# Layer 2's bias through PSUM by ScalarE for one half of a group, and one normalisation of four on GpSimd

**Profiler page.** The page is one execution under the profiler, slowest core; times in us unless marked ns, Lnnn a source line. Parts: engine busy times, 40 slices in busy tenths (PEclk is TensorE's granted clock), DMA queues, the critical chain, the costliest instruction groups (busy, mean ns, idle before and its releaser), DMA issues.

```text
span 2688.5 us, 54276 instructions
## 1 busy us (share of the span) xinstructions
PE 2433.9 (91%) x14252; PEld 2012.4 (75%) x14252; DVE 2367.3 (88%) x5422; ACT 1785.8 (66%) x3948; POOL 1814.1 (67%) x1630
## 2 busy tenths in 40 slices
PE   0239999999999999999999999889999999999997
PEld 0028888888887878888888888677777777777775
DVE  4939999999998889999999999879999999999998
ACT  0029989989898889899998998634444444444443
POOL 2757777777776667777777777666666666666664
PEclk9969999999999999999999999999999999999999
DMA  5335666666666766666666566454444444444442
GB/s 86 92 103 181 186 185 186 188 181 184 188 185 174 169 172 186 183 183 191 181 185 185 184 189 183 145 143 139 136 138 135 137 136 134 133 131 130 122 116 58
DMA packets 231419, 419.78 MB, mean 156 GB/s; under 512 B 48884, under 2 KB 153460, under 8 KB 231004
## 3 DMA queue, kind: packets, MB, share of 16 engines
q1 hardware_dynamic: 176588, 315.35, 34.5%
q0 software_dynamic: 51200, 94.10, 18.5%
q10 hardware_dynamic: 3584, 9.83, 1.3%
HBM read 248.41 MB, written 181.85 MB: 160 GB/s over the span
## 4 chain that ended last, share of the span: by engine, by line
PE 32%; issue 28%; DVE 20%; ACT 10%; DMA 4%; POOL 3%; DVEq 2%; SPq 0%; ACTq 0%; POOLq 0%
PE psum L1035 10%; PE psum L1051 10%; DVE st_d L868 5%; ACT work L591 4%; PE psum L1019 3%; DVE st_e L985 3%; ACT xt_hi L575 3%; POOL onehot L459 3%; DVE work L908 2%; PE psum L1062 2%; DMA trow<-typ_slots 2%; PE psum L1045 2%; DVE work L895 2%; ACT work L574 2%; PE psum L1073 2%
## 5 line engine op out<-in xcount | busy, mean ns | idle before, releaser
L487 POOL TENSOR_TENSOR xt_lo<-work,xt_hi 128x512 fp32r<-128x512 f32 x392 | 502.0, 1300 | 303.2 <-ACT xt_hi L575 303.2
L908 DVE SCALAR_TENSOR_TENSOR work<-work,psum 128x1024 f32<-128x1024 f32 x400 | 486.3, 1216 | 10.9 <-issue 10.8
L914 DVE TENSOR_REDUCE work<-work 128x256 f32<-128x1024 f32 x400 | 486.3, 1216 | 7.0
L1051 PE MATMUL psum<-root_lo,ht_hi 128*128 128x256 f32 x1568 | 436.0, 278 | 0.0
L1051 PE MATMUL psum<-root_hi,ht_hi 128*128 128x256 f32 x1568 | 436.0, 278 | 0.0
L1051 PE MATMUL psum<-root_hi,ht_lo 128*128 128x256 f32 x1568 | 435.9, 278 | 0.0
L591 ACT ACTIVATE work<-work,nb_d,rs_d 128x256 f32<-128x256 f32 (+1 forms) x784 | 410.2, 614 | 1.3 <-DVE nb_d L887 1.3
L1155 PE MATMUL psum<-root_sb,work 128*128 128x256 f32 x1600 | 380.3, 381 | 0.8 <-ACT work L666 0.8
L474 POOL DMA_INDIRECT work<-agg,slot_ix x200 | 204.3, 1021 | 195.3 <-DVE work L959 186.0
L857 DVE TENSOR_TENSOR work<-psum,work 128x512 f32<-128x512 f32 x392 | 270.0, 689 | 67.0 <-PE psum L1051 41.3
L847 DVE SCALAR_TENSOR_TENSOR ht_lo<-psum,ht_hi 128x512 fp32r<-128x512 f32 x392 | 267.8, 683 | 56.5 <-ACT ht_hi L563 47.0
(11 more groups left out here) (124 smaller groups left out, 5339.0 us busy)
## 6 DMA issues: line engine op xcount, KB each, us to landing
work<-in_x SPq DMA_DIRECT2D x195, 512.0 KB, 5.8
out_y<-work SPq DMA_DIRECT2D x195, 512.0 KB
src_rows<-work SPq DMA_DIRECT2D x200, 128.0 KB, 4.0
agg<-work SPq DMA_DIRECT2D x200, 128.0 KB
work<-src_rows SPq DMA_DIRECT2D x200, 128.0 KB, 2.1
work<-agg SPq DMA_DIRECT2D x200, 128.0 KB, 2.0
trow<-typ_slots ACTq DMA_DIRECT2D x31, 240.0 KB, 3.0
work<-in_x,src_sb POOLq DMA_INDIRECT x200, 5.6
```

What stands on the lines that cost most here:

```text
L487: nc.gpsimd.tensor_tensor(xt_lo[:, b, k, 0:4 * m], xt[:, k, 0:4 * m], xt_hi[:, b, k, 0:4 * m].bitcast(F32), ALU.subtract).then_inc(xt_spli ...
L908: nc.vector.scalar_tensor_tensor(out_ap, four, scalar, w_ap, op, ALU.mult).then_inc(e.prod, 1)
L914: nc.vector.tensor_reduce(msg[:, b, :].rearrange("p (b o) -> p o b", o=4), prod[:, b, :].rearrange("p (o b i) -> p o b i", o=4, i=4), AX.X ...
L1051: last = nc.tensor.matmul(psum[0:m, ZB, a * D:(a + 1) * D], part[:, j, t * m:(t + 1) * m], root[:, j, :], start=False, stop=(a == 1 and j ...
```

**Timings so far.**

| quantity | value |
|---|---|
| time, median of 3 runs | 2679.16 us (2675.87 to 2681.4) |
| profiled execution, its own time | 2690.3 us |
| span of the profiled execution | 2688.5 us |
| mean granted TensorE clock | 0.984 of full |
| TensorE busy | 2433.9 us (91%) |
| VectorE busy | 2367.3 us (88%) |
| ScalarE busy | 1785.8 us (66%) |
| GpSimd busy | 1814.1 us (67%) |

**Computes.**

```python
def rgcn_layer(x, src, dst, edge_type, W, root, bias):
    xj = x[src]
    out0 = x @ root + bias
    def body(out, inputs):
        r, Wr = inputs
        mask = (edge_type == r).astype(x.dtype)
        s = segment_sum(xj * mask[:, None], dst, num_segments=N)
        cnt = segment_sum(mask, dst, num_segments=N)
        h = s / maximum(cnt, 1.0)[:, None]
        out = out + einsum('nbi,bio->nbo', h.reshape(N, 64, 4), Wr).reshape(N, d)
        return (out, None)
    ...
h = relu(rgcn_layer(x, src, dst, edge_type_16, W1, root1, bias1))
z = rgcn_layer(h, src, dst, edge_type_16, W2, root2, bias2)
return layernorm(x + z, axis=-1)
```

**Patch.** One of the two bias matmuls of a group, that of the first half (q = 0), is left out for every group but the very first; instead ScalarE copies the bias, broadcast in SBUF beforehand, into both halves of ZB, and the 12 matmuls accumulate onto it. That copy stands in ScalarE's step between the second ReLU and the copy of the aggregate, and the second of layer 1's two bias writes moves from ahead of the standard deviation to behind the copies of x. Of the four normalisations of a group the last goes to GpSimd, as a multiply-and-add with two scalars per partition, ahead of the two subtractions in its step; the store of y and VectorE's next reciprocal wait for its semaphore too. The remaining bias matmuls read one 256-wide row twice.

```diff
@@ sync @@
             def y_store(g, m=P):
                 sp.wait_ge(y_done, g.times(1, 1))
+                sp.wait_ge(y_last, g.times(1, 1))
                 sp.dma_start(group(y, g.n) if m == P else tail(y), zg[0:m, g.at % 2]).then_inc(y_out[g.at % 2], 16)
...
@@ gpsimd @@
+            def normalise_last(g, m=P):
+                pool.wait_ge(nb_done, g.times(1, 1))
+                nc.gpsimd.tensor_scalar(zg[0:m, g.at % 2, 3, :], zg[0:m, g.at % 2, 3, :], rs_d[0:m, 3:4],
+                                        nb_d[0:m, 3:4], ALU.mult, ALU.add).then_inc(y_last, 1)
...
             for k in range(NCH):
+                if k <= NG:
+                    normalise_last(Idx(k), size(Idx(k)))
                 if k + 3 <= NG:
                     low_x(Idx(k + 3), 0, size(Idx(k + 3)))
                     low_x(Idx(k + 3), 1, size(Idx(k + 3)))
...
@@ scalar @@
+            def seed_z(g, m=P):
+                act.wait_ge(z_added, g.times(2))
+                nc.scalar.copy(psum[0:m, ZB, :].rearrange("p (a d) -> p a d", a=2),
+                               b2_seed[0:m, :].unsqueeze(1).broadcast_to([m, 2, D])).then_inc(z_seeded, 1)
...
             def normalise(g, m=P):
                 act.wait_ge(nb_done, g.times(1, 1))
-                for t in range(4):
+                for t in range(3):
...
                 if not past(g1):
                     relu(g1, 1, size(g1))
+                if not past(g1):
+                    seed_z(g1, size(g1))
+                aggregate_copy(n)
                 if not past(g2):
                     seed(g2, 0, size(g2))
-                aggregate_copy(n)
-                if not past(g2):
-                    seed(g2, 1, size(g2))
                 if not past(n):
                     deviation(n, size(n))
                 if not past(g3):
                     xt_copy(g3, 0, size(g3))
                     xt_copy(g3, 1, size(g3))
+                if not past(g2):
+                    seed(g2, 1, size(g2))
                 if not past(n):
                     normalise(n, size(n))
...
@@ vector, scales @@
                     dve.wait_ge(y_done, g.n)
+                    dve.wait_ge(y_last, g.n)
...
@@ tensor @@
             def layer2(g, q, m=P):
                 pe.wait_ge(h_split, g.times(2, 2))
-                if g.at > 0 or q > 0:
-                    pe.wait_ge(z_added, g.times(2, q))
-                nc.tensor.matmul(psum[0:m, ZB, :], ones_r[:, 0:m], b2_rows[:, :, :].rearrange("p a d -> p (a d)"),
-                                 start=True, stop=False)
+                seeds = q == 0 and (g.i is not None or g.at > 0)
+                if seeds:
+                    pe.wait_ge(z_seeded, g.times(1))
+                else:
+                    if q > 0:
+                        pe.wait_ge(z_added, g.times(2, q))
+                    nc.tensor.matmul(psum[0:m, ZB, :].rearrange("p (a d) -> p a d", a=2), ones_r[:, 0:m],
+                                     b2_rows[:, :].unsqueeze(1).broadcast_to([P, 2, D]), start=True, stop=False)
```

More of the change, by code:

```diff
@@ L121, in program @@
         b1_cols = sb("b1_cols", [P, 2])
-        b2_rows = sb("b2_rows", [P, 2, D], F32R)
+        b2_seed = sb("b2_seed", [P, D])
+        b2_rows = sb("b2_rows", [P, D], F32R)
         ones_r = sb("ones_r", [P, G], F32R)
@@ L238, in program @@
                              "sd_done", "nb_done", "y_done"))
-        seeded = sem("seeded")
+        seeded, z_seeded, y_last = sem("seeded"), sem("z_seeded"), sem("y_last")
         stats_done, aggr_done, rs_done = sem("stats_done"), sem("aggr_done"), sem("rs_done")
@@ L260, in program @@
                                     "y"))
-        LD_CONST = 14 * 16
+        LD_CONST = 15 * 16
         def col(tensor, n):
@@ L290, in _ @@
                 sp.dma_start(dst_ap, src_ap).then_inc(ld_const, 16)
+            sp.dma_start(b2_seed[:, :], b2[1:2, :].broadcast_to([P, D])).then_inc(ld_const, 16)
             for j in range(2):
@@ L713, in _ @@
             nc.vector.memset(b1_rows[:, :].bitcast(F32), 0.0)
-            nc.vector.memset(b2_rows[:, :, :].bitcast(F32), 0.0)
+            nc.vector.memset(b2_rows[:, :].bitcast(F32), 0.0)
             nc.vector.memset(first_carry[0:1, :, :], 0.0)
@@ L824, in _ @@
             nc.vector.tensor_copy(b1_rows[0:2, :], bias_sel[:, 0:D])
-            nc.vector.tensor_copy(b2_rows[0:2, 0, :], bias_sel[:, D:2 * D])
-            nc.vector.tensor_copy(b2_rows[0:2, 1, :], bias_sel[:, D:2 * D])
+            nc.vector.tensor_copy(b2_rows[0:2, :], bias_sel[:, D:2 * D])
             nc.vector.tensor_copy(root1_hi[:, :, :], root1_sb[:, :, :])
@@ L1052, in layer2 @@
                                 psum[0:m, ZB, a * D:(a + 1) * D], part[:, j, t * m:(t + 1) * m], root[:, j, :],
-                                start=False, stop=(a == 1 and j == 1 and part is ht_hi and root is root2_hi))
+                                start=False, stop=(a == 1 and j == 1 and part is ht_hi and root is root2_hi),
+                                skip_group_check=seeds)
                 last.then_inc(z_done, 1)
```

**After the run.** New time over old: 1.0099, so slower.

The changed kernel takes 2705.78 us (median of 4 runs, 2702.07 to 2709.73) against 2680.14 us before in the same comparison: ratio 1.0099, 95% interval 1.008 to 1.0117. The forecast was 2640 us, in a range of 2616 to 2690. The profiled execution of the changed kernel took 2706.55 us; the one of before was 10 us above its median, so the two spans (2688.5 and 2704.7 us) lie closer together than the medians.

A forecast was written before the change was run, and what follows sets the result against it. The prediction took TensorE to bound the loop over 196 groups, with the other engines able to follow. A saving of about 0.2 us per group, 196 times, gave 39 us off and a forecast of 2640 us, range 2616 to 2690.

The forecast's parts named there:

- TensorE set the pace of the kernel before: Loop over 196 groups: TensorE sets the pace at 7.81 us per group, busy all 500 us from 1000 to 1500 us.
- The size of TensorE's saving: TensorE, per group: one of two bias matmuls goes, 0.23 us back to back, so 0.2 to 0.23 us come off.
- The price on ScalarE: ScalarE, per group: a copy replaces one normalisation, about 0.1 to 0.2 us more, below waits of 0.38 plus 0.40 us.
- VectorE was expected to follow: VectorE, per group: it can follow until its wait for TensorE, 0.22 us, is used up.
- GpSimd's normalisation was expected to fit: GpSimd, per group: the normalisation, 0.65 us, fits into 1.46 us of idle time ahead of the subtraction.
- The slow case: GpSimd: multiply-and-add costs 2.45 us, its loop becomes 8.8 us and the kernel about 2870 us; chance of slower 0.14.

**Why the prediction was wrong.**

**The main cause.** The kernel became slower because layer 1's second bias write was moved, in ScalarE's program order, from a place where ScalarE waited anyway to a place behind that wait, on a ring of dependences of ScalarE and VectorE. With this one write put back and the rest of the change kept, the kernel took 2650.42 us, 1.25% less than before (interval 1.1 to 1.4%), instead of 2705.78. With this move alone, made in the kernel before, it took 2792.16 us against 2683.81.

**The ring, read from the timelines.** It runs: standard deviation of group n on ScalarE; behind it in ScalarE's queue the copies of x, the normalisations and the first ReLU of the next group; then VectorE, which needs this ReLU for the low part of h, then makes statistics, the second low part, statistics again and the moments; and these release the next standard deviation. ScalarE in the kernel before (start, length, engine, line, tiles; in brackets the idle time before it and its releaser):

```profile
1200.69 0.60 ACT L563 ACTIVATE ht_hi<-psum 128x512 fp32r<-128x512 f32 x1
...
1203.33 0.69 ACT L580 ACTIVATE psum<-ones_r,b_cols 128x512 f32<-128x512 f32 x1
1204.39 0.30 ACT L585 ACTIVATE sd_d<-mv_d,eps_col 128x4 f32<-128x4 f32 x1 [0.36 <-DVE mv_d L879]
...
1206.49 2.10 ACT L591 ACTIVATE work<-work,nb_d,rs_d 128x256 f32<-128x256 f32 x4
1208.48 0.60 ACT L563 ACTIVATE ht_hi<-psum 128x512 fp32r<-128x512 f32 x1
```

and in the changed kernel, ScalarE and then VectorE:

```profile
1199.93 0.70 ACT L597 ACTIVATE psum<-ones_r,b_cols 128x512 f32<-128x512 f32 x1
1201.45 0.30 ACT L602 ACTIVATE sd_d<-mv_d,eps_col 128x4 f32<-128x4 f32 x1 [0.82 <-DVE mv_d L897]
...
1203.56 0.72 ACT L597 ACTIVATE psum<-ones_r,b_cols 128x512 f32<-128x512 f32 x1
1204.18 1.59 ACT L608 ACTIVATE work<-work,nb_d,rs_d 128x256 f32<-128x256 f32 x3
1205.66 0.60 ACT L580 ACTIVATE ht_hi<-psum 128x512 fp32r<-128x512 f32 x1
...
1209.35 0.30 ACT L602 ACTIVATE sd_d<-mv_d,eps_col 128x4 f32<-128x4 f32 x1 [0.81 <-DVE mv_d L897]
```

```profile
1199.67 0.67 DVE L865 SCALAR_TENSOR_TENSOR ht_lo<-psum,ht_hi 128x512 fp32r<-128x512 f32 x1
...
1206.29 0.69 DVE L865 SCALAR_TENSOR_TENSOR ht_lo<-psum,ht_hi 128x512 fp32r<-128x512 f32 x1 [0.48 <-ACT ht_hi L580]
1206.90 0.74 DVE L886 BATCH_NORM_STATS2 st_d<-work 128x6 f32<-128x256 f32 x2
1207.56 0.67 DVE L865 SCALAR_TENSOR_TENSOR ht_lo<-psum,ht_hi 128x512 fp32r<-128x512 f32 x1
1208.15 0.75 DVE L886 BATCH_NORM_STATS2 st_d<-work 128x6 f32<-128x256 f32 x2
...
1209.03 0.28 DVE L897 BATCH_NORM_AGGREGATE mv_d<-st_d 128x2 f32<-128x6 f32 x3
```

The pieces of the ring are differences of these starts:

| piece | before, us | after, us |
|---|---|---|
| standard deviation to the end of the copies of x | 2.10 (1204.39 to 1206.49) | 2.11 (1201.45 to 1203.56) |
| bias write | - | 0.62 (to 1204.18) |
| normalisations, to the first ReLU | 1.99 (to 1208.48) | 1.48 (to 1205.66) |
| first ReLU to the next standard deviation | 3.70 (1200.69 to 1204.39) | 3.69 (1205.66 to 1209.35) |
| sum | 7.79 | 7.90 |

So 0.51 us left the ring with the normalisation and 0.62 us entered it with the bias write; 0.11 us on 196 groups would be 22 us. From the first to the last standard deviation (195 steps) a group took 7.86 us on average before (199.13 to 1732.50) and 7.95 us after (196.40 to 1745.89). That is 16 us in all, the whole difference of the two profiled spans (2688.5 and 2704.7 us). The medians are 25.6 us apart; the profiled execution of before was 10 us above its median, and why was not taken apart.

A sum around a closed ring is always the time of one round, whatever sets the pace, so the 7.79 us of before do not by themselves show a ring without room. Two kernels in which the ring does set the pace give its length. From the changed kernel's 7.90 us, less the bias write's 0.62 and with the normalisation's 0.51 put back, 7.79 us are left. From the 8.40 us per group of the kernel with the move alone, less 0.62, 7.78 us are left. So in the kernel before the ring was about as long as TensorE's round of 7.81 us, and in 500 to 800 us of it the chain of waits already runs through VectorE and ScalarE:

```profile
by line: issue 30.8%; DVE st_d L868 18.5%; ACT work L591 12.7%; ACT xt_hi L575 10.1%; ACT ht_hi L563 5.9%; ACT work L574 5.2%; DVE mv_d L879 4.3%; DVE work L908 4.1%; DVE work L857 2.4%; DVE ht_lo L847 1.3%; ACT sd_d L585 1.3%; DVEq L846 0.
```

**Step by step.**

- That TensorE set the pace of the kernel before, as its chain of waits shows in 1000 to 1500 us, was right for that stretch but not the whole: at 7.81 us per group it was level with the ring at about 7.79. Taking 0.23 us from TensorE alone, by the bias copy in PSUM with four normalisations left on ScalarE, gave no gain (ratio 1.0019, 1.001 to 1.0029). ScalarE was then busy 481 of 500 us.
- The size of TensorE's saving was right. With the bias write back in place, TensorE alone makes up the chain again at 7.58 us per group, 0.23 less.
- The price on ScalarE is the step that failed. The prediction balanced one normalisation given away against one copy added, 0.1 to 0.2 us, and set that against ScalarE's waits of 0.38 us for TensorE and 0.40 us for VectorE. It had no term for the moved bias write, which put 0.62 us per group into the ring. And it took the 0.40 us at the standard deviation for room on the whole of ScalarE's round: that wait is part of the ring, and can only hide work that stands ahead of it. There it did hide the new copy; work behind it lengthens the ring in full.
- VectorE was expected to follow to the end of its wait for TensorE. It did so only with the bias write back; in the changed kernel its wait moved to ScalarE's ReLU, 23.4 us in 63 groups.
- GpSimd's normalisation was expected to fit, and did: 561 ns, against 650 estimated, and alone it left the time all but unchanged (ratio 0.9986, 0.9976 to 0.9995). The slow case the prediction named, GpSimd as the limit at 2870 us, did not come; the loss came from an engine it had counted as having room.

**What the queue did.** In the changed kernel the bias write waits for nothing but VectorE's second low part of the group ahead. That ended at 1200.34 (1199.67 and 0.67 long), and ScalarE idled for 0.82 us up to 1201.45; yet it ran at 1203.56, behind the standard deviation and the copies of x. The Trainium skill, PSUM — Partial Sum Buffer, section Engine vs sequencer instructions, says that ScalarE's queue is strictly first in, first out; the trace agrees, with 0.82 us idle in front of an instruction that stood later in the queue and was ready.

**What to carry to other kernels.**

A wait on an in-order engine is room only for work placed ahead of the instruction that waits; ask of every moved instruction, also of one that is not new, on which side of the engine's longest wait it stood and stands. Before crediting a saving on the engine that is busy all the time, add up the work, without the waits, along the longest loop of dependences through the other engines: where it is as long as that engine's round (about 7.79 and 7.81 us here), both must be shortened together. Here the normalisation on GpSimd alone gained 0.14% and the bias copy for layer 2 alone lost 0.19%, but both together, with the bias write kept ahead of the standard deviation, gained 1.25%.

**What the hardware showed that was not expected.**

On GpSimd a multiply-and-add of 256 float32 with two scalars per partition took 561 ns (2.2 ns per element), less than half per element of its integer comparison with bfloat16 output, 3060 ns for 640 in the kernel before (4.8 ns), from which the slow case of the prediction had been reckoned. The Trainium skill, GPSIMD Engine Reference, section Engine selection, calls one-input elementwise work on GpSimd roughly line-rate. In this trace VectorE's statistics over 256 float32 took 414 ns, and GpSimd's 561 ns are 1.36 times that. As the two are different operations and only one size was measured, it stays open how much of the difference is rate and how much is a fixed cost.

Moving one 0.7 us instruction per group within one engine's order, with nothing else changed, cost 108 us, 4% of the whole kernel, in the one run that was made of it.
